# Decoder layer 3: maxima, cross-attention steps and exponential banks of the fused attention schedule

**Trace summary.** One profiled execution on the slowest core, in us unless ns is written; L12 is line 12 of the kernel. 1 busy time (PEld: TensorE's weight loads), 2 busy tenths in 40 slices (PEclk: granted clock), 3 DMA queues, 4 the chain that ended last, 5 costly groups with the idle time before them and its releaser, 6 DMA issues. The chain is left out here.

```text
span 1105.0 us, 15955 instructions
## 1 busy us (share of the span) xinstructions
PE 818.9 (74%) x5961; PEld 594.5 (54%) x5969; DVE 612.3 (55%) x1414; ACT 348.9 (32%) x683; POOL 316.2 (29%) x318
## 2 busy tenths in 40 slices
PE   4974797882677185689788755999999796167994
PEld 2542453581353073577655333577877685144994
DVE  2644872323669962885666777765335347942222
ACT  1110474330121111155545542444343231111331
POOL 1344200203248724232211211000034154615232
PEclk9985798896678676999978876999999998558998
DMA  9302200361000004453463000000000000005684
GB/s 372 141 1 77 69 15 2 89 195 32 20 1 1 0 1 88 95 119 67 119 185 84 3 1 1 1 1 1 1 2 1 1 1 1 0 1 196 208 286 142
DMA packets 44678, 72.44 MB, mean 66 GB/s; under 512 B 4817, under 2 KB 36737, under 8 KB 43033
## 3 DMA queue, kind: packets, MB, share of 16 engines
q1 hardware_dynamic: 38921, 65.72, 20.1%
q0 software_dynamic: 1728, 3.59, 0.9%
q10 hardware_dynamic: 3952, 2.10, 0.7%
HBM read 58.65 MB, written 15.89 MB: 67 GB/s over the span
## 5 line engine op out<-in xcount | busy, mean ns | idle before, releaser
L847 DVE TENSOR_REDUCE space<-PS 128x2 f32<-128x512 f32 x128 | 83.4, 686 | 41.1 <-PE PS L651 40.6
L2542 DVE TENSOR_REDUCE space<-PS 128x2 f32<-128x512 f32 x64 | 43.2, 689 | 80.5 <-PE PS L2239 80.3
L831 ACT ACTIVATE annex<-PS 128x384 f32<-128x384 f32 (+1 forms) x128 | 67.1, 544 | 61.0 <-PE PS L662 29.3
L2258 PE MATMUL PS<-space 64*128 64x256 f32 x256 | 67.9, 410 | 4.6 <-issue 4.6
L2278 PEld LDWEIGHTS PS<-space 128*128 128x128 f32 x512 | 61.8, 193 | 17.4 <-issue 16.5
L2278 PE MATMUL PS<-space 128*128 128x65 f32 x512 | 69.1, 282 | 0.2 <-ACT space L2360 0.2
L1947 POOL TENSOR_TENSOR space<-space 128x1536 f32<-128x1536 f32 x16 | 54.6, 3441 | 32.7 <-ACT space L1820 26.4
L2239 PE MATMUL PS<-space 64*128 64x256 f32 x256 | 62.7, 400 | 0.1
L1170 PE MATMUL PS<-space 128*128 128x128 f32 x444 | 55.3, 278 | 6.0 <-issue 2.5
L2360 ACT ACTIVATE space<-PS 128x512 f32<-128x512 f32 x64 | 37.1, 596 | 66.4 <-PE PS L2259 66.3
L2589 POOL TENSOR_SCALAR var_eps<-moments 128x2 f32<-128x2 f32 x16 | 3.5, 220 | 185.8 <-DVE moments L2371 185.8
(11 more groups left out here) (492 smaller groups left out, 2211.5 us busy)
## 6 DMA issues: line engine op xcount, KB each, us to landing
space<-in_e_l_ffn SPq DMA_DIRECT2D x22, 768.0 KB
space<-in_e_l_ffn SPq DMA_DIRECT2D x23, 192.0 KB, 2.7
l_ffn_sorted<-in_slots SPq DMA_DIRECT2D x2, 1584.0 KB, 25.6
space<-l_attn_scratch_k SPq DMA_DIRECT2D x8, 384.0 KB
space<-l_ffn_sorted SPq DMA_DIRECT2D x10, 264.0 KB, 4.6
weights<-in_w_l_xattn SPq DMA_DIRECT2D x1, 2504.0 KB, 15.3
weights<-in_w_l_attn SPq DMA_DIRECT2D x1, 2124.0 KB, 11.7
space<-l_xattn_scratch_q SPq DMA_DIRECT2D x4, 512.0 KB, 3.5
```

What stands on the lines that cost most here:

```text
L831: nc.scalar.activation(P[:, u % 8, 0:keys], PS[:, 3 + u % 2, 0:keys], ACT.Exp).then_inc(exp_done, 1)
L847: nc.vector.tensor_reduce(m[:, :, at_h], max_bank(u).rearrange("p (c k) -> p c k", c=2), AX_X, ALU.max).then_inc(max_done, 1)
L2258: nc.tensor.matmul(out, kk[:, 128 * kc:128 * kc + 128], q, start=True, stop=False)
L2542: nc.vector.tensor_reduce(MX[:, b % 2, :, h], PS[:, max_bank[a], :].rearrange("p (c k) -> p c k", c=2), AX_X, ALU.max).then_inc(max_done, 1)
```

**Starting point.**

| | before |
|---|---|
| median of 3 runs | 1107.37 us |
| profiled execution: its own time | 1106.81 us |
| profiled execution: span | 1105.0 us |
| busy PE / DVE / ACT / POOL | 818.9 / 612.3 / 348.9 / 316.2 us |
| exponential of one unit, ScalarE L2360 | 64 times, mean 596 ns |
| VectorE reduction of the cross products, L2485 | 2.28 us for one tile |
| GpSimd products of one tile, L2604 | 4487 ns mean |
| GpSimd values of one tile, L2615 | 5460 ns mean |

**Task.**

```python
x = x + _L2_ffn_ref(_layernorm(x), ...)
x = x + _L3_attn_ref(_layernorm(x), ...)        # 16 heads of 64, softmax over the query axis
x = x + _L3_xattn_ref(_layernorm(x), ctx_1024, ctx_1024, ...)
x = x + _L3_ffn_ref(_layernorm(x), ...)

def _L3_attn_ref(x, ...):
    pattern = einsum('bhid,bhjd->bhij', k, q) / 8
    prob = softmax(pattern, axis=-2)
    out = einsum('bhis,bhid->bhsd', prob, v)
    return concat(out) @ Wo + bo

def _L3_xattn_ref(query, key, value, ...):      # attends over the 16 heads of one token
    energy = einsum('nhld,ngld->nlhg', q, k)
    attn = softmax(energy / sqrt(128), axis=3)
    out = einsum('nlhg,ngld->nhld', attn, v)
    return (layernorm(out) * ln_g + ln_b) @ Wo.T + bo
```

**Modification.** Four edits to the step plan, none to an operation. (1) The job "M" of sequence 3 is placed one step after its last first scores instead of three (step 56 instead of 58). (2) The projections t and o of each sequence are placed within steps 3 to 6 after its last second scores instead of 4 to 10, the cross-attention starts with the step of the last o, its xk and xv are asked for two and one steps ahead of that, and the pieces behind it stand closer together; for the last two sequences the tile done by VectorE is summed and weighed ahead of the one done by GpSimd, and sequence 2's xw is put some steps later than its xo. (3) All second scores use PSUM banks 3 and 4 alone. (4) The wait of TensorE for all maxima ahead of unit 43 goes, and ScalarE waits for them ahead of its copies into the shared banks.

```diff
--- before.py
+++ after.py
@@ -2035,7 +2035,7 @@
         if u % 2:
             norms[second_at(u) + 2].append(u // 2)
     max_bank = [(0, 1, 3, 4)[a % 4] if a < HEADS else a % 2 for a in range(UNITS)]
-    exp_bank = [3 + i % 2 if i < ALONE else (0, 1, 3, 4)[(i - ALONE) % 4] for i in range(UNITS)]
+    exp_bank = [3 + i % 2 for i in range(UNITS)]
     user_before = lambda banks, u: max((x for x in range(u) if banks[x] == banks[u]), default=None)
     count, job_at, piece_at = collections.defaultdict(int), {}, collections.defaultdict(list)
 
@@ -2053,10 +2053,11 @@
         piece_at[step].append(what)
 
     for b in range(B):
-        place(first_at(16 * b + 15) + 3, "M", b, 0)
+        place(first_at(16 * b + 15) + (3 if b < B - 1 else 1), "M", b, 0)
+    for b in range(B):
         for i in range(6):
-            place(second_at(16 * b + 15) + 4 + i + i // 3, ("t", "t", "o")[i % 3], b, i)
-    first_x = [job_at["o", b, 5] + 1 for b in range(B)]
+            place(second_at(16 * b + 15) + (3, 3, 4, 4, 5, 6)[i], ("t", "t", "o")[i % 3], b, i)
+    first_x = [job_at["o", b, 5] for b in range(B)]
     f = place(PLAN["f1"][0], "w", 0, 0)
     piece(f + 1, "weights", 0)
     place(-20, "b", 0, 0)
@@ -2078,21 +2079,23 @@
             place(second_at(16 * b) - 6 + i, "v", b, i)
         f = first_x[b]
         piece(f, "cross", b)
-        place(f, "xk", b, 0)
-        place(f + 1, "xv", b, 0)
+        place(f - 2, "xk", b, 0)
+        place(f - 1, "xv", b, 0)
         piece(f + 1, "normedx", b)
         f = place(f + 2, "xT", b, 0)
         f = place(f + 1, "xq", b, 0)
-        for i, what in ((1, "products"), (3, "sum0"), (5, "sum1"), (5, "shift"), (6, "expx"), (7, "dens"), (7, "values"),
-                        (9, "weigh0"), (12, "weigh1"), (12, "scale"), (13, "out"), (14, "normedo")):
-            if b in SHARED and what[:-1] in ("sum", "weigh"):
-                continue
-            piece(f + i, what, b)
-            if b in SHARED and what in ("products", "values"):
-                piece(f + i, "sum1" if what == "products" else "weigh1", b)
-                piece(f + i, "sum0" if what == "products" else "weigh0", b)
-        f = place(f + 15, "xo", b, 0)
-        place(f + 1, "xw", b, 0)
+        if b in SHARED:
+            for i, what in ((0, "products"), (2, "sum1"), (3, "sum0"), (4, "shift"), (5, "expx"), (6, "dens"), (6, "values"),
+                            (7, "weigh1"), (8, "weigh0"), (9, "scale"), (10, "out"), (11, "normedo")):
+                piece(f + i, what, b)
+            f = place(f + 12, "xo", b, 0)
+            place(f + (5 if b < B - 1 else 1), "xw", b, 0)
+        else:
+            for i, what in ((1, "products"), (3, "sum0"), (4, "sum1"), (4, "shift"), (5, "expx"), (6, "dens"), (6, "values"),
+                            (8, "weigh0"), (9, "weigh1"), (9, "scale"), (10, "out"), (11, "normedo")):
+                piece(f + i, what, b)
+            f = place(f + 12, "xo", b, 0)
+            place(f + 1, "xw", b, 0)
     jobs = sorted((step,) + job for job, step in job_at.items())
     number = {j[1:]: i for i, j in enumerate(jobs)}
     FROM, TO = PLAN["in"][0], jobs[-1][0] + 1
@@ -2247,8 +2250,6 @@
                     pe.wait_ge(max_placed, 16 * 6 * (i // HEADS + 1))
                 if i == 0:
                     pe.wait_ge(max_done, HEADS)
-                if i == ALONE:
-                    pe.wait_ge(max_done, UNITS)
                 if earlier is not None:
                     pe.wait_ge(exp_done, earlier + 1)
             for kc in range(2):
@@ -2334,6 +2335,7 @@
                     act.wait_ge(multiplied, products_before(b - 1) - 2)
                 dst = {"xk": KX, "xv": VX, "xq": QX}[kind][:, b % 2]
                 if b in SHARED and kind != "xk":
+                    act.wait_ge(max_done, UNITS)
                     nc.scalar.copy(PS[:, SHARED[b] + (kind != "xq"), 0:128], out[:, 128:256]).then_inc(beside, 1)
                 ins = nc.scalar.copy(dst, out[:, 0:256].rearrange("p (t d) -> p t d", t=2))
             ins.then_inc(free[bank_of[i]], 1)
```

**Effect.** The kernel needs nearly the same time, 0.39% less.

| | before | after |
|---|---|---|
| median | 1106.04 us (20 runs, 1100.18 to 1110.84) | 1100.91 us (20 runs, 1095.55 to 1112.86) |
| profiled execution: own time / span | 1106.81 / 1105.0 us | 1095.55 / 1093.7 us |
| busy PE / DVE / ACT / POOL | 818.9 / 612.3 / 348.9 / 316.2 us | 815.3 / 611.6 / 349.3 / 316.2 us |

The ratio of after to before is 0.9961, 95% interval 0.9945 to 0.9978: about 5 us faster, where 12.5 us were forecast. The profiled execution is the fastest of the twenty, so its span tells too much. Nothing that the change moves stands ahead of the first query job of the self-attention (the first matmul of L2176, L2179 after), yet that job starts at 677.9 us before and at 672.7 us after. Of the 11.3 us between the two spans, 5.2 lie ahead of the change, 3.6 in its stage, and 2.6 behind it.

A forecast was written before the change was run, and what follows sets the result against it. TensorE was taken to bound the kernel until the last values, then VectorE's chain: 915 + 19.2 + 24.6 gives the stage's end at 959 instead of 973 us, 14 us less. Predicted 1093.5 us, range 1086 to 1103 us.

The forecast's parts named there:

- The gap of TensorE: TensorE's 4.6 us gap ahead of second scores: turning the maxima two steps earlier lets two pair steps cover it.
- The last values of the heads: On TensorE, they move from 911.45 to about 915 us, as about 8 us of work goes between the heads.
- The start of VectorE's chain: VectorE's products of sequence 2 start near 915 us instead of 929.26, their queries about a step behind the last heads.
- Two banks: In a pair step two exponentials take 1.2 us, under the 2.00 us of values multiplied meanwhile, so little cost.
- The chain's length: On VectorE, 19.2 us from products of sequence 2 to those of sequence 3, then 24.6 us to the last addition's end.
- the 14 us by which the stage had been forecast to end sooner: End of the stage, the last addition on VectorE, at 959 us instead of 973.
- The queries of sequence 3: At 942.55 us in the kernel before, they should be there by 931 us.

**Why the prediction was right in direction and wrong in size.**

The main cause of the small gain: the change is two things of opposite sign. Turning the last maxima earlier is worth more than the whole change: alone on the kernel before it took the kernel from 1104.9 to 1087.8 us (ratio 0.984, interval 0.978 to 0.989), with the stage 12.7 us shorter in the trace. The rest (earlier cross-attentions, closer pieces, two banks) gives 9.1 us of that back: it starts VectorE's last chain 1.0 us sooner, but its new order of pieces makes that chain 54.4 us long, where with the maxima alone it was 44.2; with the order mended in two places and all else as changed it was 46.1. With the maxima put back and only the rest done, the kernel was slower than before, 1111.0 us, ratio 1.004.

- **The gap of TensorE, forecast to go: right, but mis-sized.** The 4.6 us ahead of the second scores of the last sequence were the table of maxima being filled (SyncE issues its six DMAs for 4.06 us of them), and they went, but for a wait of 1.5 us. The forecast priced the gap alone. Behind it the granted clock was 0.66 for 5 us; the queries of sequence 1 stood behind it, so that GpSimd's products of that sequence began 10.8 us later than with the maxima alone; and the delayed work met GpSimd's next products, where two normalisations took 4.74 us instead of 0.60. With the maxima alone the last values end 6.7 us and the next products start 13.1 us sooner.
- **The last values of the heads, forecast about 3.5 us later: right (3.2 us), in part by luck.** The forecast set 4.6 us won at the gap against about 8 us of cross work put between the heads. Measured, the maxima alone won 6.7 us and the rest cost 9.8 (237.7 against 227.9 us): both terms were about 2 us too small, and cancelled.
- **The start of VectorE's chain, forecast 237 us after the first query job: right** (237.2 measured), **but put down to the wrong edit.** With the maxima alone it starts at 238.3 us; on top of that, bringing the cross-attentions forward adds 1.0 us. Without the maxima's turn it started at 246.1 and 252.7 us in two traces, against 251.4 in the kernel before.
- **Two banks, forecast to cost little: right**, with 0.2 us of wait in the trace.
- **The chain's length: the step that failed.** The prediction added the old 19.2 and 24.6 us to the new start, as if a chain could be shifted whole. It measured 26.3 and 28.1 us, 10.6 more, and these ate most of the 14 us by which the stage had been forecast to end sooner. Shifted against the rest, its pieces met other neighbours in each engine's order: 4.45 us in which VectorE stood for an output of sequence 3 while a sum of sequence 2 behind it was ready; 2.89 us for a scaling of 0.63 us that stood behind 4.48 us of products on GpSimd; and 2.1 us in which two normalisations (2.69 instead of 0.60 us) ran beside GpSimd's values. The cure shows it: moving the scaling one step ended the stage 3.1 us sooner (2.0 of them in the stretch aimed at), moving the softmax ahead of the output additions 5.4 us, both together 8.2 us, and the chain was 46.1 us where 43.8 had been forecast. In all three the heads ended within 0.4 us of where the changed kernel's do, so what came back had not been lost there.
- **The queries of sequence 3, forecast at 253 us after the first query job: wrong**, they came at 261.4. TensorE had waited 7.2 us for the two slow normalisations, so this is the same loss seen from TensorE; VectorE was at its own work until it began the products they serve.

The waits in order are what the Trainium skill leads one to look for: its page PSUM — Partial Sum Buffer, section "Engine vs sequencer instructions", says that "ScalarE/VectorE/GpSimdE queues are strict FIFO". The trace agrees: 4.45 us of an idle engine with ready work one place further back. The third loss has its rule in SBUF — State Buffer, section "Who interferes with whom": a VectorE tensor_scalar can take the port pair that it shares with GpSimd, and waits for a whole GpSimd instruction that was issued first, while a tensor_reduce on trn2 does not contend. The trace agrees on both: 2.69 and 4.74 us against 0.60 for the former, and 2.28 us for a reduction (at 912.84 after the change) begun beside GpSimd's products against 2.29 for one (at 919.89) with GpSimd idle.

What stays open: the split of the 9.1 us between the closer pieces and the earlier start was tested by reordering, not by undoing each; the two banks weren't run alone; no run put the last head's normalisation back ahead of the products of sequence 2, which by the trace made the late output late; and the timed gains of the maxima alone and of both order edits exceed those of the stage by some 5 us, for which no trace gives a cause.

**What to carry to other kernels.**

When a hand-placed schedule is moved, don't add the old lengths of a chain to its new start: write down, for each in-order engine, what now stands ahead of each piece and whether it is ready by then, for a piece of 0.6 us behind a 4.5 us neighbour costs what the neighbour costs. Time a combined change by its parts; here one line of the four edits was faster than all of them. And compare traces from a mark ahead of the change: 5.2 of the 11.3 us between these two spans had nothing to do with it.

**What the runs showed of the hardware.**

TensorE's clock can stay low long after the gap that lowered it, and not equally long each time. With the maxima put back, the gap of 5.7 us was followed by 18 us (879 to 897 us) at a granted clock of 0.50 with TensorE busy throughout, and a step of two heads took 6.0 us (884.85 to 890.89) instead of 3.2. In another traced execution of that kernel the same gap was followed by 6 us at 0.50 and 6 us at 0.65, and in the kernel before the change a gap of 4.6 us by 5 us at 0.66. In the changed kernel a wait of 2.6 us behind the last values had the same sort of echo: the granted clock was 0.51 in the 6 us that followed, and an output projection of sixteen matmuls took 3.52 us instead of 1.95.
